# First key units ahead of the queries, the mask turned by TensorE, and the scan's sums read in runs of 32

### What does this kernel compute?

```python
def _L0_xattn_ref(query, key, value, mask, Wq, bq, Wk, bk, Wv, bv, Wo, bo):   # 16 heads of 16
    q = _proj(query, Wq, bq); k = _proj(key, Wk, bk); v = _proj(value, Wv, bv)
    scores = jnp.einsum('bhqd,bhkd->bhqk', q, k) / jnp.sqrt(jnp.float32(D_K))
    scores = jnp.where(mask[:, None] == 0, jnp.float32(NEG_INF), scores)
    x = jnp.einsum('bhqk,bhkd->bhqd', jax.nn.softmax(scores, axis=-1), v)
    ...
def _L0_attn_ref(x, A, Bp, Cp, Dp, Wg, bg, gamma, beta):                      # a scan over 256 steps
    xg = x * jax.nn.sigmoid(jnp.einsum('bld,ed->ble', x, Wg) + bg)
    def step(s, xt):
        s = jnp.einsum('bdn,dnm->bdm', s, A) + xt[..., None] * Bp
        return s, jnp.einsum('bdn,dn->bd', s, Cp) + Dp * xt
    ...
x = x + _L0_xattn_ref(_layernorm(x), ctx_1024, ctx_1024, mask_BxSxS2_ik1, ...)
x = x + _L0_attn_ref(_layernorm(x), ...)
x = x + _L0_ffn_ref(_layernorm(x), ...)
x = x + _L1_xattn_ref(ctx_1024, _layernorm(x), ...)   # then a self-attention and a second expert layer
```

### Which lines change?

The first four key units of batch 0 are projected before the queries are turned and projected, and the loads are issued in the order of that use; VectorE splits the queries after those four units. The turned mask is no longer loaded: after each unit of values TensorE multiplies two 128-key pieces of the converted mask (as weights) by an identity, and ScalarE takes the result into `maskT`; the units that ScalarE takes become 32 for each batch. In the scan ScalarE writes the output weights turned, so that the terms of the first batch lie with the 32 steps of a block next to each other; the last context tile is turned between the two sums.

```diff
...
@@ -376,6 +375,12 @@
             return eng.tensor_tensor(
                 t_, ST[:, m, :, bb, :].unsqueeze(2).broadcast_to([P, NBK - 1, TAU, NST]),
                 kC[:, :, m, :].unsqueeze(1).broadcast_to([P, NBK - 1, TAU, NST]), ALU.mult)
+
+        def out_terms_turned(eng, t_, m, bb):
+
+            return eng.tensor_tensor(
+                t_, ST[:, m, :, bb, :].unsqueeze(3).broadcast_to([P, NBK - 1, NST, TAU]),
+                kW[:, m, :, :].unsqueeze(1).broadcast_to([P, NBK - 1, NST, TAU]), ALU.mult)
         def ctx_views(b):
             return a["ctxT"][bass.ds(b, 1), :, :].rearrange("b (c p) k -> p (b c) k", p=P)
...
@@ -433,19 +438,23 @@
                 return sp.dma_start(dst, a[name]).then_inc(s_, 16)
             sp.dma_start(X[:, :, :], a["x"].rearrange("b (t p) d -> p (b t) d", p=P)).then_inc(x_in, 16)
-            load(RV[:, 0:512].rearrange("p (c n) -> p c n", c=DC), "WqT", wqa_in)
-            load(WA[:, 0, :, :], "WkT", wa_in)
-            load(WA[:, 1, :, :], "WvT", wa_in)
-            load(WA[:, 2, :, :], "WoT", wa_in)
+            load(WA[:, 0, :, :], "WkT", wka_in)
+
+            def context_in(b, pieces=range(4)):
+                for k in pieces:
+                    sp.dma_start(ctxT[:, :, 1024 * k:1024 * k + 1024],
+                                 ctx_views(b)[:, :, 1024 * k:1024 * k + 1024]).then_inc(ctx_in[k], 16)
+
+            context_in(0, (0,))
             load(cols[:, 0:24], "cols", cols_in)
             load(sel16[:, :], "sel16", cols_in)
             load(sel64[:, :], "sel64", cols_in)
+            load(RV[:, 0:512].rearrange("p (c n) -> p c n", c=DC), "WqT", wqa_in)
+            context_in(0, (1,))
+            load(WA[:, 1, :, :], "WvT", wa_in)
+            load(WA[:, 2, :, :], "WoT", wa_in)
             load(kP[:, 0:2, :, :], "A", scan_in)
-
-            def context_in(b):
-                for k in range(4):
-                    sp.dma_start(ctxT[:, :, 1024 * k:1024 * k + 1024],
-                                 ctx_views(b)[:, :, 1024 * k:1024 * k + 1024]).then_inc(ctx_in[k], 16)
+            context_in(0, (2, 3))
             ctx_t = a["ctx"].rearrange("b (t p) d -> (b t) p d", p=P)
...
@@ -453,19 +462,15 @@
                 sp.dma_start(ctile[:, u, :, :], ctx_t[bass.ds(i * 4, 4), :, :].rearrange("t p d -> p t d"))\
                     .then_inc(landed[u], 16)
-            context_in(0)
             for b in range(B):
                 def mask_piece(i):
                     s_ = i % 2
                     if i >= 2:
-                        sp.wait_ge(mask_ready, 8 * b + i - 1)
-                    if i < 4:
-                        src = a["mask"][bass.ds(b, 1), i // 2 * P:(i // 2 + 1) * P, i % 2 * 2048:(i % 2 + 1) * 2048]\
-                            .rearrange("b p k -> p (b k)")
-                    else:
-                        src = a["maskT"][bass.ds(b, 1), :, (i - 4) * 2048:(i - 3) * 2048].rearrange("b p k -> p (b k)")
+                        sp.wait_ge(mask_ready, 4 * b + i - 1)
+                    src = a["mask"][bass.ds(b, 1), i // 2 * P:(i // 2 + 1) * P, i % 2 * 2048:(i % 2 + 1) * 2048]\
+                        .rearrange("b p k -> p (b k)")
                     sp.dma_start(maskw[:, s_, :], src).then_inc(mask_in[s_], 16)
                 if b:
...
@@ -515,19 +516,19 @@
                     sp.dma_start(key_parts[bass.ds(b, 1), q // 4, :, :, bass.ds(q % 4 * 1024, 1024)]
                                  .rearrange("b g p k -> p (b g) k"), parts[q % PLACES]).then_inc(kp_d[q % PLACES], 16)
                     if b == 0 and q == 1:
+                        for m in range(DC):
+                            sp.wait_ge(qa_out, (m + 1) * 5)
+                            sp.dma_start(qry_parts[m].rearrange("g p k -> p g k"), qparts[:, m, :, :]).then_inc(qa_d, 16)
+                    if b == 0 and q == 2:
                         sp.wait_ge(qa_d, 32)
-                    if 1 <= q <= KEY_SLOTS:
-                        queries_in(q - 1, q - 1)
+                    if 2 <= q <= KEY_SLOTS + 1:
+                        queries_in(q - 2, q - 2)
                     if q == 5:
                         for k in range(PLACES):
                             sp.wait_ge(kp_d[k], 16 * (2 * b + 1))
                     if 5 <= q <= 6:
                         keys_in(q - 5, q - 5)
-                mask_piece(4)
-                mask_piece(5)
                 keys_in(2, 2)
-                mask_piece(6)
-                mask_piece(7)
                 keys_in(3, 3)
                 for k in range(PLACES):
                     sp.wait_ge(kp_d[k], 16 * (2 * b + 2))
...
@@ -801,11 +801,15 @@
                     high(3)
                     middle(2)
                     middle(3)
+                    if b == 0 and i == 0:
+                        ln_evac(0)
                 for n in range(NPJ):
                     act.wait_ge(pja_mm, b * NPJ + n + 1)
-                    act.activation(val[:, 2 * n:2 * n + 2, :].rearrange("p k d -> p (k d)"), RB[n % 4][:, :],
-                                   ACT.Copy).then_inc(pja_out, 1)
+                    k = n // 2 * 2
+                    dst = maskT[:, k:k + 2, :].rearrange("p k q -> p (k q)") if n % 2 else \
+                        val[:, k:k + 2, :].rearrange("p k d -> p (k d)")
+                    act.activation(dst, RB[n % 4][:, :], ACT.Copy).then_inc(pja_out, 1)
                 def maxima_rows(h, u):
                     act.wait_ge(a_turned, b * H + h + 1 + ONE)
...
@@ -894,6 +898,10 @@
                     e = TILES_FIRST + j // TILE_EVERY
                     tile_normed(e, e % 4)
                     tile_turned(e - 1, (e - 1) % 2)
+            act.wait_ge(conv, K_READY + 2 * DC * B)
+            for m in range(DC):
+                act.activation(kW[:, m, :, :], kC[:, 0:TAU, m, :].rearrange("p j n -> p n j"), ACT.Copy)\
+                    .then_inc(turned_weights, 1)
             for e in range(TILES_FIRST + DC * (TAU + 1) // TILE_EVERY, TILES):
                 tile_normed(e, e % 4)
                 tile_turned(e - 1, (e - 1) % 2)
...
@@ -1078,17 +1086,22 @@
             pe.sem_inc(a_turned, ONE)
             pe.sem_inc(c_sum, 2)
             pe.sem_inc(tile_turn, 4)
-            pe.wait_ge(consts, 5)
-            pe.wait_ge(wqa_in, 16)
-            ln_pe(0, 0)
-            pe.wait_ge(ln_out, DC)
-            wqa = RV[:, 0:512].rearrange("p (c n) -> p c n", c=DC)
-            for m in range(DC):
-                for c in range(DC):
-                    mm = pe.matmul(PJ[m][:, :], wqa[:, c, m * P:(m + 1) * P], XT[:, c, :],
-                                   start=(c == 0), stop=(c == DC - 1))
-                mm.then_inc(qa_mm, 1)
-            pe.wait_ge(wa_in, 48)
+
+            def queries_a():
+                pe.wait_ge(consts, 5)
+                pe.wait_ge(kp_r, 4 + 2)
+                ln_pe(0, 0)
+                pe.wait_ge(ln_out, DC)
+                pe.wait_ge(wqa_in, 16)
+                pe.wait_ge(kp_r, 4 + 4)
+                wqa = RV[:, 0:512].rearrange("p (c n) -> p c n", c=DC)
+                for m in range(DC):
+                    for c in range(DC):
+                        mm = pe.matmul(PJ[m][:, :], wqa[:, c, m * P:(m + 1) * P], XT[:, c, :],
+                                       start=(c == 0), stop=(c == DC - 1))
+                    mm.then_inc(qa_mm, 1)
+
+            pe.wait_ge(wka_in, 16)
             for b in range(B):
                 if b:
                     post_sums(pe, b - 1)
...
@@ -1096,9 +1109,10 @@
                     for e in range(4):
                         if i < 2 and e % 2 == 0:
                             pe.wait_ge(ctx_in[2 * i + e // 2], 16 * b + 16)
+                            pe.sem_inc(waited, 1)
                         if b and i == 0 and e == 2:
                             post_project(pe, b - 1)
-                        if b == 0 and i == 0 and e >= 2:
+                        if b == 0 and i == 1 and e >= 2:
                             pe.wait_ge(qa_out, 5 * (e - 2) + 1)
                         pe.wait_ge(kp_r, b * NPK + i * 4 + e + 1)
                         for c in range(DC):
@@ -1106,15 +1120,33 @@
                             mm = pe.matmul(RB[e][:, :], WA[:, 0, c, i // 2 * P:(i // 2 + 1) * P], ctxT[:, c, k:k + 512],
                                            start=(c == 0), stop=(c == DC - 1))
                         mm.then_inc(kp_mm, 1)
-                def values(n):
+                    if b == 0 and i == 0:
+                        queries_a()
+                if b == 0:
+                    pe.wait_ge(wa_in, 32)
+
+                def bank_free(n):
                     if n < 4:
                         pe.wait_ge(kp_r, b * NPK + NPK + n + 1)
                     pe.wait_ge(pja_out, b * NPJ + n + 1)
+
+                def values(i):
+                    bank_free(2 * i)
                     for kk in range(2):
                         for c in range(DC):
-                            mm = pe.matmul(RB[n % 4][:, kk * D:(kk + 1) * D],
```

(76 more changed lines are left out.)

### What did one profiled run look like?

The page is one execution under the profiler, slowest core; times in us unless marked ns, Lnnn a source line. Parts: engine busy times, 40 slices in busy tenths (PEclk is TensorE's granted clock), DMA queues, the critical chain, the costliest instruction groups (busy, mean ns, idle before and its releaser), DMA issues.

```text
span 2049.7 us, 41184 instructions
## 1 busy us (share of the span) xinstructions
PE 1952.2 (95%) x14376; PEld 1262.6 (62%) x14440; DVE 1390.1 (68%) x1939; ACT 1273.2 (62%) x2018; POOL 1164.0 (57%) x1143
## 2 busy tenths in 40 slices
PE   7899999899998898999999999999999999997998
PEld 3555555555554654677667766686667766775556
DVE  5677764688875955767777776757777767774433
ACT  4477775377777913767676666746776767672231
POOL 5788886688882000666575756655756667574000
PEclk9999999899998899999999999999999999998999
DMA  9623237644324521000000000200000000001100
GB/s 327 181 55 67 49 100 228 184 95 98 89 67 146 196 90 42 9 9 8 0 8 8 8 0 8 90 9 1 8 8 8 5 3 8 8 0 43 71 1 11
DMA packets 57317, 120.07 MB, mean 59 GB/s; under 512 B 7659, under 2 KB 35838, under 8 KB 51455
## 3 DMA queue, kind: packets, MB, share of 16 engines
q1 hardware_dynamic: 57218, 118.79, 19.8%
HBM read 96.48 MB, written 22.28 MB: 58 GB/s over the span
## 4 chain that ended last, share of the span: by engine, by line
PE 86%; ACT 5%; DVE 4%; DMA 2%; issue 2%; SPq 1%; POOL 0%; DVEq 0%; ACTq 0%; POOLq 0%
PE proj_bank L1303 24%; PE turn_bank L1392 12%; PE score_bank L1379 8%; PE proj_bank L1168 6%; PE score_bank L1128 5%; PE proj_bank L1379 4%; PE turn_bank L1153 4%; PE turn_bank L1148 2%; PE proj_bank L1153 2%; DMA RS<-maskT_dram 2%; PE score_bank L1420 1%; PE proj_bank L1148 1%; PE score_bank L1257 1%; ACT RX L866 1%; PE turn_bank L1106 1%
## 5 line engine op out<-in xcount | busy, mean ns | idle before, releaser
L740 POOL TENSOR_TENSOR RV<-RV,RS 128x512 f32<-128x512 f32 x480 | 612.4, 1276 | 67.4 <-ACT RS L929 30.1
L1942 DVE TENSOR_TENSOR RS<-RS,turn_bank 128x1024 f32<-128x1024 f32 (+1 forms) x288 | 314.1, 1156 | 56.4 <-PE turn_bank L1323 56.3
L740 POOL TENSOR_TENSOR RV<-RS 128x512 f32<-128x512 f32 x32 | 41.0, 1283 | 489.0 <-ACT RS L929 489.0
L929 ACT ACTIVATE RS<-RS 128x1024 f32<-128x1024 f32 (+1 forms) x288 | 288.8, 1003 | 5.4 <-DVE RS L1942 4.6
L1392 PE MATMUL turn_bank<-RS,RV 128*64 128x256 f32 x2176 | 258.6, 387 | 7.0 <-DVE OA L1931 7.0
L970 ACT ACTIVATE RS<-score_bank 128x1024 f32<-128x1024 f32 x192 | 179.4, 952 | 101.6 <-DVE WA L1919 51.1
L1303 PE MATMUL proj_bank<-RK,RX 128*128 128x128 f32 x2048 | 240.7, 276 | 1.1 <-issue 1.1
L1303 PEld LDWEIGHTS proj_bank<-RK,RX 128*128 128x128 f32 x2048 | 236.1, 192 | 9.0 <-issue 7.3
L1303 PE MATMUL proj_bank<-RX,RK 128*64 128x512 f32 x1024 | 230.3, 592 | 2.0 <-ACT RK L917 1.2
L675 POOL TENSOR_TENSOR RK<-RK 128x256 f32<-128x256 f32 (+3 forms) x309 | 192.5, 623 | 55.5 <-POOL RK L675 37.1
L1917 DVE TENSOR_TENSOR WA<-score_bank,WA 128x1024 f32<-128x1024 f32 (+1 forms) x160 | 178.9, 1118 | 63.1 <-PE score_bank L1379 57.5
(11 more groups left out here) (295 smaller groups left out, 3273.2 us busy)
## 6 DMA issues: line engine op xcount, KB each, us to landing
RX<-ctx_dram SPq DMA_DIRECT2D x32, 512.0 KB, 4.4
RS<-key_parts SPq DMA_DIRECT2D x32, 384.0 KB, 5.1
RX<-ctxT_dram SPq DMA_DIRECT2D x8, 1024.0 KB, 10.0
RS<-mask_dram SPq DMA_DIRECT2D x8, 1024.0 KB, 7.0
RS<-key_parts SPq DMA_DIRECT2D x32, 256.0 KB, 5.5
RS<-maskT_dram SPq DMA_DIRECT2D x8, 1024.0 KB, 9.1
context_normed<-RX SPq DMA_DIRECT2D x16, 512.0 KB, 3.0
RX<-context_normed SPq DMA_DIRECT2D x16, 512.0 KB, 7.6
```

What stands on the lines that cost most here:

```text
L740: pool.tensor_tensor(acc[:, u, :], bank_c(u, 0) if n == 1 else acc[:, u, :], bank_c(u, n), ALU.add)\
L929: act.activation(e, e, ACT.Exp).then_inc(c_exp, 1)
L1942: dve.tensor_tensor(x, x, TP[0][:, S:2 * S].unsqueeze(1).broadcast_to(list(x.shape)), ALU.add)\
```

### How long did it take before?

| what | value |
|---|---|
| median of 3 runs | 2049.7 us |
| profiled execution: time, span | 2051.5 us, 2049.7 us |
| granted TensorE clock, mean | 0.977 |
| TensorE busy | 1952.2 us (95%) |
| VectorE, ScalarE, GpSimd busy | 1390.1 us (68%), 1273.2 us (62%), 1164.0 us (57%) |
| chain that ended last | PE 86%, ACT 5%, DVE 4%, DMA 2% |
| `RS<-maskT_dram` in that chain | 2% of the span |
| loads of `maskT` | 8 of 1024 KB, median 9.1 us to landing |

### What was predicted before the run?

The prediction saw three places that can move the end, the scan's sums on TensorE the largest, with VectorE taking over then. 10 us plus 2 or 3 turned 2049.7 into 2037 us, range 2027 to 2045.

### Faster or slower?

Change in run time: -0.31%.

The changed kernel takes 2044.52 us, the median of 22 executions (2038.72 to 2048.48), against 2051.11 us before (22 executions): ratio 0.9969, 95% interval 0.9959 to 0.9979. It is faster by 0.31%, 6.6 us by the medians. The time lies inside the predicted range, 2027 to 2045, at its upper edge; the forecast gain of 12.7 us is about twice the measured one.

What follows compares the result with a forecast made beforehand.

Steps and rivals of the forecast that it cites:

- the scan's sums: Scan, TensorE: slow half put down to the stride; about 6 us per half instead of 12, end 10 us earlier.
- what bounds the stage then: Scan: VectorE takes over, free at 718.2 after the first sum; product, reduction and short addition end at about 726.5.
- the two batches in front: Both batches before the scan: turned mask without DMA gains 1 to 2 us each; new key and query order about 0.
- the chain's mask loads: Turned mask's DMA, 9.52 us of the first batch's chain and 12.64 of the second's, goes; little of that comes back.
- about 4 us of transposing: Batches in front, TensorE: 64 small transposing matmuls per batch replace the mask's DMA, at about 4 us.
- an unsized wait for the first head's stored keys: Batches in front: TensorE will now wait for the first head's stored keys instead of the mask's loads; no size given.
- The sum: Whole kernel: 10 us from the scan plus 2 or 3 from the front, so 2049.7 becomes 2037 us.

Runs made afterwards that it cites:

- the front's part alone: The changed kernel with the scan's part undone, leaving the new order of keys and queries and the turned mask: 2051.92 us, ratio 1.0004 against the kernel before.

### Why was the prediction right in its main term and wrong in its sum?

**Right: the scan's sums, 10 us.** The prediction put the slow sums down to their reading one float in 16 and expected about 6 us for each half and 10 us at the second addition (from its rows, 0.415 us for 512 columns, it put 224 columns at 0.19 us; that makes 0.18). With only the scan's part of the change put into the kernel before, the stage from the attention's end to the second addition took 103.9 us instead of 114.1 us, and 103.8 to 104.0 us in three traces of kernels that hold the whole change. This is the main cause of the measured gain: that part alone made the kernel faster by 0.60% (interval 0.37% to 0.84%), some 12 us. The stage gives 10 of them. Six of those eight executions ran at a mean clock of 0.977 or more, against 10 of 23 of the kernel before, so a part of the rest is luck. At a granted clock of 1.00 the 32 matmuls of one half took 6.07 us instead of 12; at 0.76 they took 8.01 us. The Trainium skill, on the page "SBUF — State Buffer", section "Specifications (TRN2)", says that a 16-byte line of the memory has to be hit at least twice for full bandwidth; floats 64 bytes apart hit each line once, and the traces agree: 0.377 us at a granted clock of 0.94 against 0.19 us at 1.00 for the same 224 columns.

**Right: what bounds the stage then.** VectorE was said to be free at 718.2 us, after the first sum, and to set the end. It waited 0.54 us for the first sum instead of 5.86 us, and finished its additions at 725.9 us, against 726.5 us forecast; in that trace its products had begun 1.3 us earlier than in the one that the forecast was read from (701.6 against 702.8 us).

**Wrong: 2 to 3 us for the two batches in front.** The step that failed took the chain's mask loads, 9.52 us in the first batch and 12.64 us in the second, off as if little stood behind them (a second load of the first batch, 8.76 us, stood in the same chain): it put about 4 us of transposing in their place, and an unsized wait for the first head's stored keys. With the order of keys and queries and the turned mask alone, the kernel took 2051.92 us against 2052.64 us, ratio 1.0004 (0.9993 to 1.0015); with the turned mask alone the ratio was 1.0011 (1.0000 to 1.0022). So by the medians the term measures about 0, and among executions at a mean clock of 0.977 and above it is a loss of 1.6 us, which so few executions leave uncertain (2050.9 us, nine executions, against 2049.3 us, ten).

What stood close behind the loads was TensorE's own work. With the mask turned by TensorE, 14 of its 16 units of values, with the maxima's scores between them, fill the first batch's chain of waits without a gap from 53.27 to 84.85 us, and each unit now carries four transposing matmuls of 0.22 us together, 3.5 us in all. In the kernel before, one execution had two mask loads in this chain and another only one, with TensorE's units of values behind it until 84.3 us; the first scores for the exponents started at 85.1 and 85.5 us. The wait that came new was one for banks and not for stored keys: 0.61 and 1.01 us for the splits of the last key units and 0.75 us behind ScalarE, where TensorE had waited 0.96 us before. In all, the first batch's first scores for the exponents start at 86.4 to 88.4 us in four traces with the turned mask, against 85.1 to 85.7 us in four without it.

**Not in the sum: a stage behind the scan that takes two times.** The sum carried the scan's gain to the end unchanged. At the expert layer right behind the scan the changed kernel stood 11.7 us ahead in the first pair of traces (740.3 against 752.0 us), and 5.4 us were left at the end. Six us went in the self-attention. Its stretch from the exponents' scores to the first projection, in the kernel before and in the changed one (their us; PE, PEld, DVE, ACT, POOL busy (count); PEclk, DMA share, GB/s):

```profile
1925.90:1950.00 24.10, 23.97 (x196) 15.78 (x196) 6.44 (x7) 9.63 (x14) 0.00 (x0) 0.86 0.00 1
```

```profile
1913.70:1943.90 30.20, 30.16 (x196) 18.80 (x196) 6.43 (x7) 9.64 (x14) 0.00 (x0) 0.66 0.01 1
```

The same 196 matmuls take 6.1 us more, VectorE's and ScalarE's work is unchanged to 0.01 us, and the granted clock is 0.66 instead of 0.86: TensorE stays at the lower of its two levels, 1.2 instead of 2.4 GHz, for more of the stretch. In the stretch just ahead, the clock is 1.00 in both kernels and TensorE is busy for 29.2 us of 30.9. The change does not touch this code, and the loss isn't the change's own: the kernel before, profiled a third time, had 30.10 us at 0.66 there, and a kernel with the scan's part alone had 24.10 us at 0.86. Of 22 executions of the changed kernel, 11 ran at a mean clock of 0.978 to 0.980 and took 2040.8 us in the mean, 11 at 0.975 to 0.976 and 2047.4 us. The median falls between the groups, so it says less than it seems. The kernel before has the same two groups: in another set of executions, 10 of 23 at 0.977 to 0.978 and 2049.3 us, 13 at 0.973 to 0.976 and 2054.3 us. So the loss made the first pair of traces look worse than the change is, but it meets both kernels about equally often, and by this it does not explain what is missing from the medians.

On the page "TensorE: Matmul & The Clock Gate", section "A second HAM failure mode: psum-queue depth-cycling", the Trainium skill says that short idle spells of TensorE between groups of matmuls can make its clock go back and forth between the two levels. The traces show the two levels in this stage; with matmuls added between its groups, the changed kernel still had 35.40 us at 0.76 there, where the kernel before had 27.50 us at 1.00. So the added matmuls did not hold the clock here, and why it falls in one execution and not in another is open.

**What stays open.** The scan's part alone gained 0.60%, the front's part alone nothing, and the whole change 0.31% and, with another set of executions, 0.44% (interval 0.28% to 0.61%). Of the 12.7 us forecast, 6.1 us are missing by the medians; the front's term, 0 or a loss of 1.6 us instead of 2 to 3 us gained, is 2 to 5 us of that, and the rest is not settled. Both traces of the whole change lost the 6 us in the self-attention, and one of three traces of the kernel before did. Over all executions this was counted by the mean clock alone, which names the stage only roughly. The front's part alone and the turned mask alone were in the lower group in 1 of 20 executions, the changed kernel in 14 of 28: how often it comes is not the same in all kernels, and the cause is open. That the median lies inside the forecast range is luck as well: the half of the executions at the lower clock has 2047.4 us.

### What carries over to other kernels?

Read a matmul's time per column against its neighbours' at the same granted clock: a stage at 1.7 ns a column beside one at 0.8 shows a reading pattern that can be mended by writing the operand in another order, and here that was the whole gain. A load that the chain of waits names is worth its duration only if no other wait stands close behind it; list those waits, the freeing of banks first, and the work that the waiting engine still has to do, before counting it. And when a stage's rows differ in the granted clock from one execution to the next, state the forecast for both and compare executions at like clocks: here the medians hid that the turned mask alone costs 5.2 us.

### What did the runs show of the hardware?

Reading one float in 16 cost TensorE about half its rate with f32 columns (0.377 us at a granted clock of 0.94 and 0.19 us at 1.00 for 224 columns). A stage with TensorE busy for 29.2 of 30.9 us was followed, at the same place of the program, by a fall to half clock in all eight traces without added work: short in five (the stretch takes 24.0 to 24.1 us, at a mean granted clock of 0.86), long in three (30.1 to 30.2 us, at 0.66). So one program has two times, 5.0 us apart in the kernel before and 6.5 us in the changed one. Filling the stage with matmuls that nobody reads cost 18 to 19 us and did not remove the fall: in the filled kernel before, the clock was 1.00 in the middle stretch and 0.89 in the next one (columns as above):

```profile
1964.30:2004.80 40.50, 35.98 (x257) 28.74 (x255) 17.75 (x29) 10.36 (x15) 0.00 (x0) 0.89 0.00 1
```
